# Casting the high halves of a Q/K projection for two heads at once, and moving Q's low halves by DMA

### What does this kernel compute?

```python
x = x + _layernorm(_L0_attn_ref(_layernorm(x, axis=-1), ...), axis=-1)
# in _L0_attn_ref:
qk = x @ W_qk
q, k = jnp.split(qk, 2, axis=-1)
v = x @ W_v
...
dots = jnp.einsum('bhid,bhjd->bhij', q, k) * SCALE
attn = jax.nn.softmax(dots + bias[None], axis=-1)
out = jnp.einsum('bhij,bhjd->bhid', attn, v)
...
x = x + _layernorm(_L0_ffn_ref(_layernorm(x, axis=-1), ...), axis=-1)
```

### What does the change do?

ScalarE first copies the whole 128 x 512 projection of a pair of heads from PSUM to a float16 buffer, `pair_hi` (three places, one for each bank), and then copies from that buffer to the own partitions of Q1 or K1 of either head. VectorE waits only for the first copy and forms the low halves of both heads in one 128 x 512 subtraction, into KL as before for K and into a new buffer QL for Q. QL reaches Q2 by a further DMA in `cross`, two more for each group (eight instead of six). The sync engine also waits for the copies to Q1 and K1. VectorE's wait for the previous group's transfers moves from the first K use to the first Q use. The costs by which `paced` places the side uses, for a qk use, go from 13 to 7.

```diff
@@ -60,9 +60,9 @@
 
 SIDE = 3
 PLACES = 3
-COST = dict(max=6.3, qk=13, v=7, rows=3, mxp=3, otr=7, aT=1, y=1, xT=6.3, lg=34, pos=37, ln1=6.3, ln1_stats=28,
+COST = dict(max=6.3, qk=7, v=7, rows=3, mxp=3, otr=7, aT=1, y=1, xT=6.3, lg=34, pos=37, ln1=6.3, ln1_stats=28,
             ln_y=28, ln_x1=28, ln_xf=30)
-COPIED = dict(qk=13, ln1=7, xT=13, aT=7, y=7)
+COPIED = dict(qk=7, ln1=7, xT=13, aT=7, y=7)
 HOOKS = ("last_ln", "mxp", "ln1_stats", "ln_y", "ln_x1", "ln_xf")
 
 
@@ -358,6 +358,8 @@
         Q2 = sb("Q2", [P, H, N], F16)
         K2 = sb("K2", [P, H, N], F16)
         KL = sb("KL", [P, PAIRS, N], F16)
+        QL = sb("QL", [P, PAIRS, N], F16)
+        pair_hi = sb("pair_hi", [P, SIDE, HALF], F16)
         wqk_hi = sb("wqk_hi", [P, 2 * H * DQK], F16)
         wqk_lo = sb("wqk_lo", [P, 2 * H * DQK], F16)
         wv_hi = sb("wv_hi", [P, D], F16)
@@ -521,6 +523,7 @@
         m_ready = [sem(f"side_bank{i}_filled") for i in range(SIDE)]
         m_free = [sem(f"side_bank{i}_read") for i in range(SIDE)]
         s_mz = sem("max_rows_zeroed")
+        s_ph = sem("pair_high_halves")
         s_hi = sem("qk_hi_ready")
         s_cross = sem("qk_other_half_copied")
         s_mx = sem("max_ready")
@@ -631,16 +634,19 @@
             sp.wait_ge(s_ln1, 1)
             load_x(1)
 
-            def cross(at, schedule, hg):
+            def cross(n, at, schedule, hg):
 
                 for b, i in latest(at, where(schedule, "qk")[-2:]):
                     sp.wait_ge(m_free[b], at.count(i))
                     hold(sp, s_spass)
+                sp.wait_ge(s_hi, (n + 1) * 2 * N_QK)
+                hold(sp, s_spass)
                 for odd in range(2):
                     own = part(odd)[0]
                     other = part(1 - odd)[0]
                     sp.dma_start(heads(Q2, other, hg, odd), heads(Q1, own, hg, odd)).then_inc(s_cross, 16)
                     sp.dma_start(heads(K2, own, hg, odd), heads(K1, own, hg, odd)).then_inc(s_cross, 16)
+                    sp.dma_start(heads(Q2, own, hg, odd), QL[own, :, :]).then_inc(s_cross, 16)
                     sp.dma_start(heads(K2, other, hg, odd), KL[own, :, :]).then_inc(s_cross, 16)
 
             def max_rows(n, a, at, schedule, own, hg):
@@ -662,14 +668,14 @@
             for k, src in enumerate((sg, su)):
                 sp.dma_start(sw_st[:, k, :], src).then_inc(s_ws, 16)
             sp.dma_start(sw_st[:, 2, :].rearrange("p (c d) -> p c d", c=CS), sd.rearrange("(c p) d -> p c d", p=P)).then_inc(s_ws, 16)
-            cross(AT_FIRST, FIRST, 0)
+            cross(0, AT_FIRST, FIRST, 0)
             sp.wait_ge(s_cst, N_CST)
             rows_of = xg_dram.rearrange("(p r) d -> p (r d)", p=P)
             for c in range(SLOTS // P // T):
                 sp.dma_start(rows_of[:, c * T * DW:(c + 1) * T * DW], xfw[:].rearrange("p t d -> p (t d)")).then_inc(s_xgz, 16)
             max_rows(0, 0, AT_FIRST, FIRST, 0, 0)
             max_rows(0, 1, AT_0, SIDE_0, 1, 0)
-            cross(AT_0, SIDE_0, 1)
+            cross(1, AT_0, SIDE_0, 1)
             sp.wait_ge(s_late, E + 3)
             for dst, src in ((wout[:], W_out), (bout[0:1, :], b_out[None, :])):
                 sp.dma_start(dst, src).then_inc(s_wf, 16)
@@ -686,12 +692,12 @@
 
             def second(n, at, schedule):
                 max_rows(n, 1, at, schedule, 1, 1)
-                cross(at, schedule, 0)
+                cross(n + 1, at, schedule, 0)
                 max_rows(n + 1, 0, at, schedule, 0, 0)
 
             def first(n, at, schedule, b):
                 max_rows(n, 1, at, schedule, 1, 0)
-                cross(at, schedule, 1)
+                cross(n + 1, at, schedule, 1)
                 sp.wait_ge(s_x1, b + 1)
                 hold(sp, s_spass)
                 load_x(b + 1)
@@ -1010,10 +1016,16 @@
                     copy(xT[:, b, h, 0, :], src).then_inc(s_hi1, 1)
                 elif kind == "qk":
                     _, pr, w, h = use
+                    both = pair_hi[:, at.bank(i), :]
+                    j = (pr * 2 + w) * NH + h
+                    if at is AT_FIRST and i >= SIDE:
+                        act.wait_ge(free, at.count(i) - 1)
+                    copy(both, src).then_inc(s_ph, 1)
+                    act.wait_ge(s_ph, nxt[0] * N_QK + j + 1)
                     for odd in range(2):
                         hd = nxt[2] * G + 2 * pr + odd
                         own = part(hd)[0]
-                        copy((Q1, K1)[w][own, hd, h * HALF:(h + 1) * HALF], src[own]).then_inc(s_hi, 1)
+                        copy((Q1, K1)[w][own, hd, h * HALF:(h + 1) * HALF], both[own]).then_inc(s_hi, 1)
                 elif kind == "aT":
                     copy(attnT[:, use[1] * HALF:(use[1] + 1) * HALF], src).then_inc(free, 1)
                 elif kind == "y":
@@ -1685,15 +1697,10 @@
                     _, pr, w, h = use
                     cols = slice(h * HALF, (h + 1) * HALF)
                     j = (pr * 2 + w) * NH + h
-                    if w == 1 and pr == 0 and h == 0 and not (isinstance(n, int) and n == 0):
+                    if w == 0 and pr == 0 and h == 0 and not (isinstance(n, int) and n == 0):
                         dve.wait_ge(s_cross, 16 * N_CROSS * n)
-                    for odd in range(2):
-                        dve.wait_ge(s_hi, n * 2 * N_QK + 2 * j + odd + 1)
-                        hd = hg * G + 2 * pr + odd
-                        own = part(hd)[0]
-                        dst = Q2[own, hd, cols] if w == 0 else KL[own, pr, cols]
-                        last = v.tensor_tensor(dst, src[own], (Q1, K1)[w][own, hd, cols], ALU.subtract)
-                    last.then_inc(free, 1)
+                    dve.wait_ge(s_ph, n * N_QK + j + 1)
+                    v.tensor_tensor((QL, KL)[w][:, pr, cols], src, pair_hi[:, at.bank(i), :], ALU.subtract).then_inc(free, 1)
                 elif kind == "v":
                     if isinstance(n, int) and n == 0:
                         dve.wait_ge(s_vset, 1)
@@ -2071,7 +2078,7 @@
 N_CST_EARLY = N_CST_IND + 1 + 2 * 6
 N_CST = N_CST_EARLY + 5 + 2 * HG + 1 + 4 + 1 + 2
 N_QK = 2 * PAIRS * NH
-N_CROSS = 6
+N_CROSS = 8
 STEPS = 2 * CR
 AHEAD = 3
 SCAT = 16 * 2 * T
```

### What did one profiled run look like?

One profiled execution on the slowest core, in us unless ns is written; L12 is line 12 of the kernel. 1 busy time (PEld: TensorE's weight loads), 2 busy tenths in 40 slices (PEclk: granted clock), 3 DMA queues, 4 the chain that ended last, 5 costly groups with the idle time before them and its releaser, 6 DMA issues.

```text
span 942.1 us, 17616 instructions
## 1 busy us (share of the span) xinstructions
PE 848.5 (90%) x6275; PEld 417.9 (44%) x6275; DVE 722.0 (77%) x1688; ACT 550.4 (58%) x802; POOL 271.1 (29%) x276
## 2 busy tenths in 40 slices
PE   3679899999999999999899999999889999998863
PEld 1133344345334434434443443444346677764433
DVE  7987787776898788689588769862587778876993
ACT  6945446645645665564565555446545677767650
POOL 7310421001412062130215133025233024444763
PEclk9789999999999999999999999999889999999997
DMA  6500640110030040012003003000201123304211
GB/s 182 159 24 2 182 135 1 31 39 1 1 90 2 2 105 11 1 32 61 3 7 93 1 1 76 16 5 13 69 6 33 50 79 115 105 29 139 77 35 34
DMA packets 52746, 48.18 MB, mean 51 GB/s; under 512 B 5577, under 2 KB 41296, under 8 KB 52666
## 3 DMA queue, kind: packets, MB, share of 16 engines
q1 hardware_dynamic: 49338, 42.39, 16.5%
q0 software_dynamic: 3328, 4.73, 1.6%
HBM read 20.72 MB, written 16.02 MB: 39 GB/s over the span
## 4 chain that ended last, share of the span: by engine, by line
PE 62%; DVE 21%; issue 7%; ACT 4%; POOL 2%; DMA 2%; SPq 1%; DVEq 0%; ACTq 0%; POOLq 0%
PE psX L1358 11%; PE psX L1309 10%; PE psS L1384 9%; PE psS L1385 8%; DVE mxh L1704 5%; PE psS L1435 3%; DVE KL L1695 3%; PE psS L1436 2%; PE psS L1437 2%; DVE probs L1918 2%; DVE bst L1570 2%; PE psS L1387 2%; PE psX L1435 2%; PE psX L1437 2%; PE psX L1436 2%
## 5 line engine op out<-in xcount | busy, mean ns | idle before, releaser
L1704 DVE TENSOR_REDUCE mxh<-psX 128x1 f32<-128x512 f32 x496 | 321.4, 686 | 92.5 <-PE psX L1312 60.0
L1045 ACT ACTIVATE probs<-psS 128x1024 f32<-128x1024 f32 x256 | 260.4, 1025 | 204.1 <-PE psS L1387 152.5
L1384 PE MATMUL psS<-Q,K 128*128 128x512 f16 x512 | 194.7, 380 | 4.5 <-issue 3.6
L1309 PE MATMUL psX<-K,Q 128*128 128x512 f16 x496 | 181.0, 386 | 14.9 <-DVE mxh L1704 7.5
L1385 PE MATMUL psS<-Q,K 128*128 128x512 f16 x512 | 194.3, 380 | 0.0
L1358 PE MATMUL psX<-probs,V 128*32 128x512 f32 x1024 | 136.4, 605 | 0.1
L1309 PEld LDWEIGHTS psX<-K,Q 128*128 128x128 f16 x496 | 46.2, 98 | 118.2 <-issue 47.5
L769 POOL TENSOR_TENSOR rstd<-vare,mhalf 128x4 f32<-128x4 f32 (+1 forms) x27 | 36.1, 1336 | 178.1 <-DVE vare L1582 165.4
L1387 PEld LDWEIGHTS psS<-devS,both_of 128*128 128x128 f16 x576 | 56.2, 98 | 68.9 <-issue 1.1
L1384 PEld LDWEIGHTS psS<-Q,K 128*128 128x128 f16 x512 | 50.3, 98 | 71.0 <-issue 21.1
L854 POOL MEMSET Q<- 1x2048 f16 x12 | 21.6, 1798 | 185.8 <-PE psX L1280 185.4
(11 more groups left out here) (254 smaller groups left out, 1619.8 us busy)
## 6 DMA issues: line engine op xcount, KB each, us to landing
xs<-in_L_attn_x_dram SPq DMA_DIRECT2D x8, 512.0 KB, 4.4
Q<-Q SPq DMA_DIRECT2D x16, 256.0 KB
K<-K SPq DMA_DIRECT2D x16, 256.0 KB
K<-KL SPq DMA_DIRECT2D x16, 256.0 KB
y_dram<-xfw SPq DMA_DIRECT2D x8, 512.0 KB, 5.6
xg_dram<-xfw SPq DMA_DIRECT2D x5, 528.0 KB, 6.0
K<-xg_dram SPq DMA_DIRECT2D x8, 330.0 KB, 3.1
Q<-in_L_ffn_rg_dram SPq DMA_DIRECT2D x8, 256.0 KB, 2.7
```

The costliest lines, as they stand in the source:

```text
L1045: nc.scalar.activation(probs[:, u % 8, :], psS[u % 2][:], ACT.Exp, scale=SCALE).then_inc(s_exp, 1)
L1309: last = mm(dst, Q1[:, hd, qt * P:(qt + 1) * P], K1[:, hd, h * HALF:(h + 1) * HALF], start=True, stop=not pieces)
L1384: mm(o, K1[:, hd, kt], Q1[:, hd, cols], start=True, stop=False)
L1704: v.tensor_reduce(mxh[:, a, g * TH + qt % TH, h:h + 1], src, AX_X, ALU.max).then_inc(free, 1)
```

### How long did it take before?

| | before |
|---|---|
| time, median of 3 | 944.11 us (944.09 to 944.21) |
| profiled execution: its time, its span | 943.78 us, 942.1 us |
| TensorE matmul busy | 848.5 us, 90% |
| VectorE busy | 722.0 us, 77% |
| ScalarE busy | 550.4 us, 58% |
| GpSimd busy | 271.1 us, 29% |
| chain that ended last | PE 62%, DVE 21%, issue 7%, ACT 4% |
| DMA | 48.18 MB, mean 51 GB/s |

### Faster or slower?

New time over old: 0.9943, so faster.

| | before | after |
|---|---|---|
| time, median of 4 | 944.10 us (942.71 to 944.21) | 937.83 us (937.10 to 939.14) |
| ratio, 95% interval | | 0.9943 [0.9927, 0.9959] |
| span of the profiled execution | 942.1 us | 936.0 us |

A forecast was written before the change was run, and what follows sets the result against it. The prediction took TensorE as nearly full in the groups (87.77 of 90 us), held back at places by VectorE. It summed -10 us in the groups, +4 in the start and +2 for transfers to -4, so 940 us, range 930 to 949.

The forecast's parts named there:

- the earlier release of the bank: In the groups: a bank comes free after 0.59 + 0.69 us instead of 2 x 0.59 + 0.69, 0.6 us sooner.
- the new placement of the side uses: In the groups, a rival from the experiments: the gain comes from lowering a projection use's cost from 13 to 7; no chance given.
- A fifth to a quarter of the 44 us reaches TensorE: In the groups: of the 44 us VectorE saves, TensorE, full otherwise, gains about 10 us.
- ScalarE gains 43 us, mostly in its slack: On ScalarE: a third copy for each of 64 qk uses, 0.67 us each, adds 43 us of work, mostly in slack.
- The net: Whole kernel: -10 us in the groups, +4 in the start, +2 for transfers, sum -4 us, so 940 us.
- The start loses 4 us: In the start: the third copy pushes devM's cast to about 34 us and the maxima to about 35.5; +4 us.
- the four projection uses behind the maxima: In the start: the four uses behind VectorE's row of 32 maxima lose 1.8 us more.
- The added transfers cost 2 us: In the cross transfers: two more issues at 0.6 to 1.2 us ahead of the next batch's load cost +2 us.
- The case for a slower kernel: Longer ScalarE bursts cost 1 us per group, pacing gives nothing, the start loses 6 us: near 950 us; slower 0.30.

### Why was the prediction right, and which of its terms were not?

The prediction was 940 us in a range of 930 to 949, faster by a small margin: -10 us in the groups from VectorE's saved subtractions, +4 us in the start from ScalarE's third copy, +2 us from the added transfers. The kernel took 937.83 us against 944.10.

**The main cause.** VectorE forms the low halves of a pair of heads in one subtraction of 128 partitions, 683 ns, instead of two of 64, 688 ns each, and saves 43.5 us of work in all. With the two subtractions put back and all else of the change kept, the kernel took 959.03 us: beside the rest of the change the single subtraction is worth 21.2 us. It is the work, and only to a small part the earlier release of the bank: with the single subtraction held back by one copy, so that a bank came free as late as before, the kernel took 938.62 us, 0.8 us more by the medians and 1.8 by the ratios to the kernel before. Nor is it the new placement of the side uses (the work woven in beside the attention units): with the old placement costs of 13 the change took 935.84 us, and the new costs of 7 alone made the kernel before slower, 946.61 us against 943.43 in the same runs.

**"A fifth to a quarter of the 44 us reaches TensorE."** This step, the 10 us off the groups, missed its size. With the new costs the single subtraction gave 21.1 us in the groups (561.2 to 540.1), half of the 44. A part of that is the placement: the new costs made the kernel before 5.0 us slower in the groups (551.2 to 556.2), while with one subtraction they made no difference there (539.9 with the old ones, 540.1 with the new). So with the old placement the single subtraction would be worth about 16 us, an estimate; two subtractions with the old costs were not run. The prediction looked at how full TensorE was (87.77 of 90 us) and took the rest to be the room for a gain. Over the groups TensorE stood idle for 28.5 us with two subtractions and 15.7 with one, for the same number of matmuls, so 12.8 of the 21.1 us were idle time; the other 8.3 lay inside what is recorded as busy (532.71 and 524.39 us). Matmuls of 512 columns start 0.22 us apart when nothing holds them, and each is recorded as 0.38 us long, so a start can be put off by up to 0.16 us and leave no idle time. The count of matmuls in a fixed window shows the loss: in 540 us TensorE started 3608 with one subtraction and 3458 with two, 4% fewer, while its busy time differed by 2.5% (522.22 and 509.29 us).

**"ScalarE gains 43 us, mostly in its slack."** The amount was right, 41.5 us, and a copy from SBUF took 628 ns as taken from another row (629). The Trainium skill, VectorE: DVE Perf Modes, section "The TRN2 errata — SBUF-src ops pay a fixed extra latency per instruction", gives ScalarE 224 cycles and one per element from SBUF against 172 from PSUM at 1.2 GHz; at 512 elements that is an estimate of 613 and 570 ns. The traces agree with the order, with 628 and 597 ns, each a little longer and 31 ns apart instead of 43. That the copies would lie in the slack held in the main outside the start: the kernel with the third copy, the transfers and two subtractions spent 5.0 us more in the groups than the kernel before with the same costs (561.2 and 556.2 us), and 2.6 of these were in group 0, where VectorE stood for the late load. That leaves 2.4 us in the six groups behind it, for the third copy and the transfers together.

**The net** came out nearly right by cancelling, and that is luck. For the groups the forecast was -10 us and +2 for the transfers, so -8; they gained 11.1 (551.2 to 540.1 us). The single subtraction gave 21.1 us there, the third copy with its transfers took 5.0, and the new costs took 5.0 beside two subtractions. A gain about twice as large as forecast met costs of 10 us, of which 2 had been forecast.

**"The start loses 4 us."** The mechanism was right and the size too small: the first exponential of group 0 moved from 59.26 to 65.15 us, by 5.9 us. Before, ScalarE worked from 16.7 us to the cast of devM, for which the first maximum waits, at 28.9 us with hardly a gap. With the third copy that cast came at 34.24 us, forecast at about 34, and the first maximum at 36.03 us, 3.1 us later, forecast at 35.5. The term that was short is that of the four projection uses behind the maxima: they lost 2.8 us and not 1.8, since ScalarE takes the first exponential in program order behind their copies, which took from 54.29 to 59.26 us before and from 57.41 to 65.15 after (four times 0.67 us would have been 2.7). Not all of it reached the end: with the old way in the start stage alone the time fell by 4.1 us to 933.72 us.

**"The added transfers cost 2 us."** The mechanism was there: the sync engine's queue was held for 8.5 us instead of 5.7 ahead of the load of the third batch, and VectorE, which takes its work in program order, stood 4.1 us for that load (0.4 before), and TensorE 3.9 us behind it. With the load issued 5.7 us sooner the change took 934.27 us, 3.6 us less by the medians and 2.8 by the ratios. For the two added issues that gives 1.7 us in proportion, and 2.7 or more if their whole delay counts; both are estimates.

**The case for a slower kernel** was that ScalarE's longer bursts put off the exponentials by 1 us in every group and that the new pacing gives nothing. Beside two subtractions the third copy and the transfers did cost 5.0 us over all groups, but they stood against a gain of 21 us. Its sum was also off as written: eight groups at 1 us and 6 us in the start make 958 us and not 950.

### What carries over to other kernels?

Here an instruction over 64 partitions cost as much as one over 128 (a subtraction 688 and 683 ns, a copy from SBUF 628 and 629): joining two such instructions of an engine that others wait for in program order was worth it, even though another engine paid one instruction more for it. Price it stage by stage, as the same exchange loses where the paying engine is the one that is waited for, as in this start stage (5.9 us later), and keep the old form there (933.72 us instead of 937.83). When the busiest engine seems full, compare how many of its instructions start in a window, not only its busy time; and look at what stands behind an added DMA issue in the same queue.

### What did the runs show of the hardware beside this?

TensorE pauses at the begin of group 5, where the loop over groups turns round, in every kernel of this document (for 2.3 to 3.6 us). In the kernel before, its chain of waits at 440 to 460 us:

```profile
448.07 3.56 issue
451.64 0.61 PE psS L1384
452.24 0.43 PE psS L1385
```

After the change, at 440 to 455 us:

```profile
447.82 2.30 issue
450.12 0.39 PE psS L1396
450.50 0.22 PE psS L1397
```

The windows of 5 us that hold this, before (450 to 455 us) and then after; the column behind the busy times is the granted clock:

```profile
450.00:455.00 5.00, 3.36 (x14) 1.93 (x15) 0.69 (x1) 0.66 (x1) 0.00 (x0) 0.66 0.02 5
```

```profile
450.00:455.00 5.00, 4.88 (x36) 2.31 (x37) 2.08 (x3) 3.36 (x5) 0.94 (x1) 1.00 0.02 5
```

Behind a pause of 3.56 us the granted clock fell to a mean of 0.66 for these 5 us and the matmuls of 512 columns stood 0.43 us apart (the 1.2 GHz level); behind one of 2.30 us it stayed at 1.00 and they stood 0.22 us apart (2.4 GHz). The length of the pause alone doesn't decide it: in the kernel before with the new costs a pause of 2.34 us was followed by the lower level, with a mean of 0.76 over the 6 us from 456:

```profile
452.70 2.34 issue
```

```profile
456.00:462.00 6.00, 6.00 (x35) 3.09 (x34) 2.57 (x4) 4.09 (x6) 1.35 (x1) 0.76 0.01 1
```

The Trainium skill, TensorE: Matmul & The Clock Gate, section "What's actually happening", says that the gate has just these two levels and follows how busy the array has lately been; the rows agree on the two levels.

Group 4, which holds this turn, is the one that gained most, 4.5 us (86.1 to 81.6 us). A part of that is the shorter pause and the kept clock, so a share of the gain in the profiled execution hangs on it: about 1.5 us, an estimate from the change with the old costs, which had a pause of 3.52 us and the lower clock there and took 83.1 us for group 4. It is not a main cause, as that kernel was no slower as a whole (935.84 us). What makes the pause and sets its length was not tried.
